# The last weighted sums of a two-layer transformer kernel: three of eight batches go to ScalarE and GpSimd, and results are loaded for two batches at a time

## The chip, the cores and the metric

The kernel runs on one core of a Trainium2 chip. The core has five engines that matter here: TensorE (PE), VectorE (DVE), ScalarE (ACT), GpSimd (POOL) and SyncE (SP), which issues most transfers. Each works through its own list of instructions in order; they wait for each other by semaphores. The metric is the device time of one execution in microseconds.

## The reference

The input x has 8 batches of 112 tokens with 256 features, and a context of 375 rows per batch. What is computed, with LN for a layer norm without weights:

```
x = x + attention0(LN(x), ctx)          # one head
x = x + experts0(LN(x))                 # 8 experts of 1024, top 2 after a Sinkhorn balance
x = x + attention1(LN(x), ctx)          # 16 heads of 16
x = x + experts1(LN(x))                 # 8 experts of 512, top 2 of a softmax

# the last line, token by token:
probs = softmax(x @ router.T);  w, sel = top_k(probs, 2)
out = w[0] * expert[sel[0]](x) + w[1] * expert[sel[1]](x)
```

The output is x after the last line, in float32, 8 x 112 x 256.

## The kernel before

`x` lies in SBUF as [112 tokens, 8 batches, 256]. Each expert layer works on tiles of 128 tokens that go to the same expert, 21 tiles (`TILES`). VectorE finds in `routing` which token goes to which place: the two weights of each token end up in `wtop` (layer, k, batch), a mask in `msk`, and the rows to gather and scatter in `gi` and `si`. GpSimd gathers the rows by indirect DMA (L506), TensorE, ScalarE and VectorE compute the tiles in phases (`experts`, `pipeline`), and the sums of each tile pile up in `yacc`. In the last phase GpSimd scatters each finished tile to the DRAM tensor `token_results` (L513, semaphore `sent`), where the results stand as 2 x 896 rows: first all results for k = 0, then for k = 1, each in the order batch, token.

What follows is the end of the layer. SP waits for all scatters and loads the results of one batch at a time into `yg` (`results_in`, L295), 112 tokens x 2 x 256, with a semaphore of its own for each batch (`gathered0` to `gathered7`). `yg` is a part of the weights' tensor `whi` under another name, so the profile calls the load `whi<-token_results`. VectorE then adds the two results to x with their weights (`combine`, L1374 and L1376), one instruction each. In layer 0 these sums are woven into the second attention, a batch at a time, where they also meet GpSimd's work for the queries (L457, L466, L472). In layer 1 nothing is left to weave them into: eight calls of `combine` stand at the end of VectorE's list (L1491), each counts up `x_done`, and SP stores two batches at a time to the output (L413) when `x_done` has reached their number, and waits for all stores at the very end. ScalarE, TensorE and GpSimd have nothing left to do then.

The order of the work is the order in which the instructions are written for each engine; nothing plans it. SP's queue of the end is: wait for `sent`, eight loads, then wait and store four times.

Of the kernel before, what the change touches and what calls it, by code (L numbers as in the profile page):

```python
# [5 lines left out]
ALU = mybir.AluOpType  # L6
# [8 lines left out]
B, T, D = 8, 112, 256  # L15
# [4 lines left out]
TOPK = 2  # L20
# [7 lines left out]
TILES = (NTOK * TOPK + E * (SLOTS - 1)) // SLOTS  # L28
# [10 lines left out]
NB = 4  # L39
SINK_ITERS, SINK_EPS = 20, 0.05  # L40
AHEAD = 3
SINK_SEGS = 3
SINK_TURNS = (SINK_ITERS - 2) // SINK_SEGS
assert SINK_SEGS * SINK_TURNS + 2 == SINK_ITERS
# [60 lines left out]
def build(nc, a):  # L105
    ctx = ExitStack()
    with ctx:
# [5 lines left out]
        def S(name):  # L113
            if name not in sems:
                sems[name] = ctx.enter_context(nc.semaphore(name))
            return sems[name]
# [6 lines left out]
        y_dram = nc.dram_tensor("token_results", [TOPK * NTOK + TILES * SLOTS, D], F32, kind="Internal").ap()  # L123
# [4 lines left out]
        x = sb("x", [T, B, D])  # L128
# [33 lines left out]
        carrier = sb("carrier", [T, 2 * NB, 1])  # L162
# [22 lines left out]
        wtop = sb("wtop", [T, 2, TOPK, B])  # L185
# [47 lines left out]
        yg = whi[0:T, 1, 0:2 * TOPK * B * D].bitcast(F32).rearrange("p (k b d) -> p k b d", k=TOPK, b=B)  # L233
# [57 lines left out]
        def results_in(eng, lay, b):  # L291

            if b == 0:
                eng.wait_ge(S("sent"), 16 * TILES * (lay + 1))
            eng.dma_start(yg[:, :, b, :], y_dram[0:TOPK * NTOK, :].rearrange("(k b t) d -> b t k d", k=TOPK, b=B)[b]  # L295
                          ).then_inc(S(f"gathered{b}"), 16)

        @block.sync
        def _(sp):
# [105 lines left out]
            with sp.Fori((PHASES[0] + 1) * E // 2, NPH * E // 2) as i:  # L405
                for v in range(2):
                    chunk_in(i * 2 + v, v, i * 2 + v - 1)
            for b in range(B):
                results_in(sp, 1, b)

            for b in range(0, B, 2):
                sp.wait_ge(S("x_done"), b + 2)
                sp.dma_start(a["out"][b:b + 2].rearrange("b t d -> t b d"), x[:, b:b + 2, :]  # L413
                             ).then_inc(S("out_done"), 16)
            sp.wait_ge(S("out_done"), 16 * B // 2)
# [2 lines left out]
        def _(pool):  # L418
# [56 lines left out]
            for lay in range(2):  # L475
                if lay == 0:
                    with pool.Fori(0, B // NB) as i:
                        for half in range(2):
                            for u in range(NB):
                                root(i * (2 * NB) + (half * NB + u + 1), u)  # L480
                    pool.wait_ge(S("la_ready"), B)
                    g(pool.memset(vst[:], 0.0))
                    pool.memset(vst[:].rearrange("p u (n w) -> p u n w", w=2 * DK)[:, :, :, DK], 1.0
                                ).then_inc(S("vst_ready"), 1)
                else:
                    pool.wait_ge(S("y_acc"), TILES * PHASES[0])
                    pool.memset(amax[:], 0.0).then_inc(S("amax_ready"), 1)
                    root1(0, 0)
                    q_halves(0, 0)
                    q_halves(0, 1)  # L490
                    root1(1, 0)
                    q_halves(1, 0)
                    q_halves(1, 1)
                    for b in range(B + 2):
                        if b + 2 < B:
                            root1(b + 2, 0)
                            q_halves(b + 2, 0)
                        if 0 <= b - 1 < B:
                            root1(b - 1, 1)
                        if b + 2 < B:  # L500
                            q_halves(b + 2, 1)

                pool.wait_ge(S("rows_known"), lay + 1)
                pool.wait_ge(S("xn_out"), 16 * (1 + B * lay))
                for s in range(TILES):
                    pool.indirect_dma_start(  # L506
                        out=yacc[:, s, :], out_offset=None, in_=xn_dram,
                        in_offset=bass.IndirectOffsetOnAxis(ap=gi[:, s:s + 1], axis=0)).then_inc(S(f"rows{s}"), 16)

                pool.wait_ge(S("tokens_known"), lay + 1)  # L510
                for s in range(TILES):
                    pool.wait_ge(S("y_acc"), TILES * (sum(PHASES[:lay + 1]) - 1) + s + 1)
                    pool.indirect_dma_start(  # L513
                        out=y_dram, out_offset=bass.IndirectOffsetOnAxis(ap=si[:, s:s + 1], axis=0),
                        in_=yacc[:, s, :], in_offset=None).then_inc(S("sent"), 16)

        def pipeline(A, X, Bf, Cf, extra=None):

# [380 lines left out]
        def _(act):  # L899
# [109 lines left out]
            def experts(lay):  # L1009
                def x_high(s):  # L1010
                    act.wait_ge(S("rows_turned"), lay * TILES + s + 1)
                    nc.scalar.copy(xThi[:, s, :, :].rearrange("p k n -> p (k n)"), pb[6 + s % 2][:, 0:KD * 128]
                                   ).then_inc(S("xT_hi"), 1)

                x_high(0)
                x_high(1)
                for p in range(PHASES[lay]):
                    ph = sum(PHASES[:lay]) + p
                    G = ph * TILES

                    def silu(s, par):
                        act.wait_ge(S("gu_ps"), s + (G + 1))
                        if s >= 2:
                            act.wait_ge(S("h_ready"), s + (G - 1))
                        elif G:
                            act.wait_ge(S("h_ready"), G)
                        nc.scalar.activation(sg[:, par, :], pb[par][:, 0:FC], ACT.Silu, scale=1.0 / WSCALE  # L1027
                                             ).then_inc(S("silu_ready"), 1)

                    def hT_high(s, par):  # L1030
                        act.wait_ge(S("hT_ps"), s + (G + 1))
                        if G or s >= 2:
                            act.wait_ge(S("y_ps"), s + (G - 1))
                        nc.scalar.copy(hThi[:, par, :, :].rearrange("p k n -> p (k n)"), pb[2 + par][:, 0:FC]  # L1034
                                       ).then_inc(S("hT_hi"), 1)

                    def split(i, v, half):
                        w_hi(((ph + 1) % 2, i * 2 + v), v, i + (ph + 1) * (E // 2), half)

                    def first_sum(s, par):  # L1040
                        act.wait_ge(S("y_ps"), s + (G + 1))
                        nc.scalar.mul(yacc[:, s, :], pb[4 + par][:, 0:D], 1.0 / WSCALE).then_inc(S("y_acc"), 1)

                    pipeline(silu, lambda s: None if p else x_high(s), hT_high,
                             lambda s, par: None if p else first_sum(s, par), split if ph + 1 < NPH else None)
# [45 lines left out]
                        unit(*unit_here(b, h - 1))  # L1091
            routing(1)
            experts(1)


        @block.vector
        def _(dve):
# [105 lines left out]
            def routing(lay):  # L1203
# [67 lines left out]
                for k, hot in enumerate((m1h, m2h)):  # L1271
                    top = rr[:] if lay == 0 else wtop[:, 1, k, :]
                    ch(nc.vector.tensor_reduce(top, pi[:], AX.X, ALU.max))
                    ch(nc.vector.tensor_tensor(tmp[:], pi[:], top.unsqueeze(2).to_broadcast([T, B, E]),
                                               ALU.is_equal))
                    ch(nc.vector.tensor_tensor(tmp[:], tmp[:], iota_e[:], ALU.mult))
                    ch(nc.vector.tensor_reduce(rl[:], tmp[:], AX.X, ALU.min))
                    ch(nc.vector.tensor_tensor(hot[:], iota_e[:], over_e(rl), ALU.is_equal))
                    if k == 0:
                        ch(nc.vector.scalar_tensor_tensor(pi[:], hot[:], -2.0, pi[:], ALU.mult, ALU.add))  # L1280
                nc.vector.tensor_tensor(msk[:], m1h[:], m2h[:], ALU.add).then_inc(S("mask_ready"), 1)
                dve.wait_ge(S("rank_ps"), lay + 1)
                ch(nc.vector.tensor_copy(cl[:], pb[3][0:T, 0:E]))
# [86 lines left out]

            def combine(lay, b):

                dve.wait_ge(S(f"gathered{b}"), 16 * (lay + 1))
                ch(nc.vector.scalar_tensor_tensor(x[:, b, :], yg[:, 0, b, :], wtop[:, lay, 0, b:b + 1],  # L1374
                                                  x[:, b, :], ALU.mult, ALU.add))
                ins = nc.vector.scalar_tensor_tensor(x[:, b, :], yg[:, 1, b, :], wtop[:, lay, 1, b:b + 1],  # L1376
                                                     x[:, b, :], ALU.mult, ALU.add)
                if lay == 0:
                    ch(ins)
                else:  # L1380
                    ins.then_inc(S("x_done"), 1)
# [107 lines left out]
            routing(1)  # L1489
            experts(1)  # L1490
            for b in range(B):  # L1491
                combine(1, b)


# [70 lines left out]
```

## Time and profile before

| | |
|---|---|
| median of 3 runs | 701.98 us (700.47 to 702.91) |
| the profiled execution | 705.11 us |
| its span, first to last instruction | 703.4 us |
| PE busy | 555.7 us (79% of the span) |
| DVE busy | 446.8 us (64%) |
| ACT busy | 306.6 us (44%) |
| POOL busy | 146.8 us (21%) |
| granted TensorE clock, mean | 0.84 |

All times of rows are microseconds from the start of the span, and the durations come from the one profiled execution, which was 3.1 us longer than the median of the runs. A row of a timeline has the start, the duration, the engine, the line, the operation and its tiles; in brackets stands how long the engine was idle before it and what ended this. Rows of the queue of an engine have a q behind its name (SPq). "Busy" counts an instruction that waits for something after it was started as busy.

### The profile page before, as it was taken

What the parts mean: (1) busy time and instruction counts of PE and PEld (TensorE: products, weight loads), DVE (VectorE), ACT (ScalarE), POOL (GpSimd) and SP (SyncE); (2) the same over time, 40 slices, a digit from 0 to 9 for tenths busy, and PEclk for the clock granted to TensorE, in tenths of its full rate; (3) what the DMA queues carried; (4) which work ended last, traced back from release to release, by engine and by line L of the source; (5) the groups of instructions that cost most, each with busy time, mean ns of one, the idle gap of its engine ahead of it and who ended that gap; (6) DMA issues with size and microseconds to landing.
All of it is one profiled execution on the core that took longest, in us unless ns stands there. A gap on an engine that the chain in (4) does not pass through costs nothing.

```text
span 703.4 us, 13541 instructions
## 1 busy us (share of the span) xinstructions
PE 555.7 (79%) x4057; PEld 388.3 (55%) x4057; DVE 446.8 (64%) x1205; ACT 306.6 (44%) x726; POOL 146.8 (21%) x171
## 2 busy tenths in 40 slices
PE   3857668784399999999995699898898516999990
PEld 2646554343266666666663477676676313665660
DVE  1584845565177688788785456878877273775454
ACT  0433445452287655554552024434445304784230
POOL 2011020001720000000465222222221007301441
PEclk9975655556599999999998557989999857999996
DMA  9461414456654344345363921312222023730116
GB/s 232 154 217 50 177 53 159 144 174 194 216 135 147 118 140 138 129 138 179 128 220 118 206 81 34 97 52 87 88 89 85 17 87 98 201 131 16 61 61 180
DMA packets 34078, 88.47 MB, mean 126 GB/s; under 512 B 4648, under 2 KB 21744, under 8 KB 33856
## 3 DMA queue, kind: packets, MB, share of 16 engines
q1 hardware_dynamic: 29984, 76.63, 34.6%
q0 software_dynamic: 4032, 11.02, 5.2%
q8 instruction: 38, 0.62, 0.4%
q14 instruction: 24, 0.20, 0.1%
HBM read 68.62 MB, written 20.55 MB: 127 GB/s over the span
## 4 chain that ended last, share of the span: by engine, by line
PE 64%; DVE 19%; issue 7%; DMA 4%; ACT 4%; POOL 1%; SPq 1%; DVEq 0%; ACTq 0%; POOLq 0%
PE bank L726 23%; PE bank L749 11%; PE bank L802 6%; DVE region L1454 5%; PE bank L737 4%; PE bank L630 2%; PE bank L866 2%; PE bank L698 1%; DMA region<-normal_rows,gi 1%; PE bank L840 1%; PE bank L591 1%; PE bank L822 1%; PE bank L851 1%; PE bank L580 1%; PE bank L653 1%
## 5 line engine op out<-in xcount | busy, mean ns | idle before, releaser
L726 PE MATMUL bank<-whi,region 128*128 x504 | 172.1, 384 | 1.2 <-DVE region L1331 1.2
L1149 DVE SCALAR_TENSOR_TENSOR wlo<-stage,whi 128x768 f16<-128x768 f32 (+1 forms) x96 | 91.3, 958 | 20.5 <-ACT whi L913 20.1
L726 PE MATMUL bank<-wlo,region 128*128 x252 | 96.7, 384 | 0.0
L1027 ACT ACTIVATE sg<-bank 128x256 f32<-128x256 f32 x126 | 48.3, 383 | 105.0 <-PE bank L726 104.4
L513 POOL DMA_INDIRECT token_results<-region,si x42 | 48.4, 1153 | 216.8 <-DVE region L1362 215.6
L1348 DVE SCALAR_TENSOR_TENSOR hh<-bank,sg 128x256 f32<-128x256 f32 x126 | 53.3, 423 | 60.5 <-ACT sg L1027 54.1
L1070 ACT ACTIVATE region<-bank 125x336 f32<-125x336 f32 x128 | 54.9, 453 | 80.5 <-PE bank L851 78.7
L913 ACT ACTIVATE whi<-stage 128x768 f16<-128x768 f32 (+1 forms) x96 | 80.4, 846 | 10.7 <-DMA stage<-in_wst 10.7
L726 PEld LDWEIGHTS bank<-whi,region 128*128 128x128 f16 x504 | 49.8, 99 | 49.6 <-issue 4.0
L749 PE MATMUL bank<-whi,hThi 128*128 x252 | 68.8, 273 | 1.1 <-DVE hTlo L1354 0.9
L1454 DVE TENSOR_REDUCE region<-bank 112x1 f32<-112x375 f32 x128 | 65.1, 539 | 7.2 <-PE bank L840 6.6
L749 PE MATMUL bank<-whi,hTlo 128*128 x252 | 68.7, 273 | 0.0
L749 PE MATMUL bank<-wlo,hThi 128*128 x252 | 68.7, 273 | 0.0
L506 POOL DMA_INDIRECT region<-normal_rows,gi x42 | 40.8, 972 | 106.3 <-DVE gi L1323 94.1
L1354 DVE TENSOR_TENSOR hTlo<-bank,hThi 128x256 f16<-128x256 f32 x126 | 52.4, 416 | 2.3 <-ACT hThi L1034 2.3
L840 PE MATMUL bank<-wlo,region 64*112 64x375 f16 x128 | 41.6, 395 | 12.6 <-DVE region L1454 12.2
L737 PE MATMUL bank<-ident,hh 128*128 128x128 f32 x252 | 48.4, 274 | 1.1 <-DVE hh L1348 0.9
L1034 ACT CAST hThi<-bank 128x256 f16<-128x256 f32 x126 | 47.2, 374 | 3.9 <-PE bank L737 3.9
L737 PEld LDWEIGHTS bank<-ident,hh 128*128 128x128 f32 x252 | 33.9, 141 | 19.0 <-DVE hh L1348 2.8
L802 PE MATMUL bank<-xnT,wq 128*128 128x112 f32 x256 | 41.0, 328 | 1.7 <-DVE upd L1441 1.3
L851 PE MATMUL bank<-region,wlo 64*125 64x112 f16 x384 | 41.0, 239 | 1.2 <-ACT region L1070 1.1
L802 PEld LDWEIGHTS bank<-xnT,wq 128*128 128x128 f32 x256 | 38.3, 238 | 4.8 <-DVE upd L1441 2.4
(235 smaller groups left out, 901.3 us busy)
## 6 DMA issues: line engine op xcount, KB each, us to landing
stage<-in_wst SPq DMA_DIRECT2D x48, 768.0 KB, 4.0
values<-region SPq DMA_DIRECT2D x8, 750.0 KB
wlo<-keys SPq DMA_DIRECT2D x8, 750.0 KB, 10.9
region<-values SPq DMA_DIRECT2D x8, 750.0 KB
keys<-region SPq DMA_DIRECT2D x24, 187.5 KB
whi<-token_results SPq DMA_DIRECT2D x16, 224.0 KB, 5.3
region<-in_ctxT SPq DMA_DIRECT2D x8, 187.5 KB
region<-in_ctxN SPq DMA_DIRECT2D x8, 187.5 KB
```

The lines of the kernel that those rows point to most:

```text
L513: pool.indirect_dma_start(out=y_dram, out_offset=bass.IndirectOffsetOnAxis(ap=si[:, s:s + 1], axis=0), in_=yacc[:, s, :], in_offset=None). ...
L726: last = pe.matmul(pb[par][:, :], st[:, s, k, :], mvg[:, w, ds(off + k * 2 * FC, 2 * FC)], start=(n == 0), stop=(n == 3 * KD - 1))
L737: last = pe.transpose(pb[2 + par][:, k * 128:(k + 1) * 128], hh[:, par, k * 128:(k + 1) * 128], ident[:])
L749: last = pe.matmul(pb[4 + par][:, 0:D], st[:, par, k, :], mvg[:, w, ds(off + KD * 2 * FC + k * D, D)], start=(n == 0), stop=(n == 3 * (FC ...
L802: last = pe.matmul(w[:, m * T:(m + 1) * T], wq1[:, k, at_:at_ + 128], xnT[:, 0, k, :], start=(k == 0), stop=(k == 1))
L840: pe.matmul(pb[n % 3][0:T, 0:KEYS], qpk[r:r + 64, b % 3, g, :], kpk[r:r + 64, b % 3, g, :], start=True, stop=True).then_inc(S("ss_ps"), 1)
L913: nc.scalar.mul(whi[:, c[0], ds(c[1] * EW + half * (EW // 2), EW // 2)], stage[:, v, half * (EW // 2):(half + 1) * (EW // 2)], WSCALE).the ...
L1070: nc.scalar.activation(eT[:, n % (2 * HP), :], pb[3 + n % 2][0:KC, 0:NKC * T], ACT.Exp, scale=DK ** -0.5).then_inc(S("e_ready"), 1)
L1149: nc.vector.scalar_tensor_tensor(wlo[:, w, at], stage[:, v, half * (EW // 2):(half + 1) * (EW // 2)], WSCALE, whi[:, w, at], ALU.mult, ALU ...
L1348: nc.vector.scalar_tensor_tensor(hh[:, par, :], pb[par][:, FC:2 * FC], 1.0 / WSCALE, sg[:, par, :], ALU.mult, ALU.mult).then_inc(S("h_read ...
L1354: nc.vector.tensor_tensor(hTlo[:, par, :, :].rearrange("p k n -> p (k n)"), pb[2 + par][:, 0:FC], hThi[:, par, :, :].rearrange("p k n -> p ...
L1454: nc.vector.tensor_reduce(amax[:, half, g, at:at + 1], pb[n % 3][0:T, 0:KEYS], AX.X, ALU.max).then_inc(S("max_ready"), 1)
```

## The change

In layer 1 the results are loaded for two batches with one DMA for each k: eight DMAs of two batches and one k in place of eight of one batch and both k. They have four new semaphores, `last_in0`, `last_in2`, `last_in4` and `last_in6`, each raised by two DMAs. The sums of batches 2, 3 and 7 (`LAST_POOL`) leave VectorE: ScalarE multiplies the two results of such a batch by their weights, in place in `yg`, and GpSimd adds them to x, one after the other, the second after the first has completed. SP's stores wait for `x_done` and for GpSimd's `x_done_pool`, each counted up to the batches of the pair. As ScalarE needs `wtop` of layer 1, VectorE tells it by a small fill in `routing(1)` that raises `weights_known`. Layer 0 is as it was.

```
+LAST_POOL = (2, 3, 7)

 SP, at its end:
-            for b in range(B):
-                results_in(sp, 1, b)
-
+            sp.wait_ge(S("sent"), 16 * TILES * 2)
             for b in range(0, B, 2):
-                sp.wait_ge(S("x_done"), b + 2)
+                for k in range(TOPK):
+                    sp.dma_start(yg[:, k, b:b + 2, :], y_dram[(k * B + b) * T:(k * B + b + 2) * T, :].rearrange(
+                        "(b t) d -> t b d", b=2)).then_inc(S(f"last_in{b}"), 16)
+
+            for b in range(0, B, 2):
+                for n in range(b, b + 2):
+                    sp.wait_ge(S("x_done_pool" if n in LAST_POOL else "x_done"),
+                               len([m for m in range(n + 1) if (m in LAST_POOL) == (n in LAST_POOL)]))
                 sp.dma_start(a["out"][b:b + 2].rearrange("b t d -> t b d"), x[:, b:b + 2, :]
                              ).then_inc(S("out_done"), 16)

 GpSimd, behind the last scatter (the loop stands behind the scatters of layer 1 only):
+            for b in LAST_POOL:
+                pool.wait_ge(S("weighted"), LAST_POOL.index(b) + 1)
+                g(pool.tensor_tensor(x[:, b, :], yg[:, 0, b, :], x[:, b, :], ALU.add))
+                pool.tensor_tensor(x[:, b, :], yg[:, 1, b, :], x[:, b, :], ALU.add).then_inc(S("x_done_pool"), 1)

 ScalarE, behind experts(1):
+            act.wait_ge(S("weights_known"), 1)
+            for b in LAST_POOL:
+                act.wait_ge(S(f"last_in{b - b % 2}"), 16 * TOPK)
+                for k in range(TOPK):
+                    ins = nc.scalar.mul(yg[:, k, b, :], yg[:, k, b, :], wtop[:, 1, k, b:b + 1])
+                ins.then_inc(S("weighted"), 1)

 VectorE, in routing:
+                if lay == 1:
+                    nc.vector.memset(carrier[:, 0, :], 0.0).then_inc(S("weights_known"), 1)
                 nc.vector.tensor_tensor(msk[:], m1h[:], m2h[:], ALU.add).then_inc(S("mask_ready"), 1)

 VectorE, in combine and at the end:
-                dve.wait_ge(S(f"gathered{b}"), 16 * (lay + 1))
+                if lay == 0:
+                    dve.wait_ge(S(f"gathered{b}"), 16)
+                else:
+                    dve.wait_ge(S(f"last_in{b - b % 2}"), 16 * TOPK)
...
             for b in range(B):
-                combine(1, b)
+                if b not in LAST_POOL:
+                    combine(1, b)
```

## Rows read from the trace of the kernel before

**Rows 1.** The page, part 4: shares of the chain that ended last, by engine.
```profile
PE 64%; DVE 19%; issue 7%; DMA 4%; ACT 4%; POOL 1%; SPq 1%; DVEq 0%; ACTq 0%; POOLq 0%
```
**Rows 2.** The chain in order of time, 686 to 704: start, duration, what.
```profile
691.55 4.34 DMA whi<-token_results
...
700.14 0.48 DVE x L1376
```
**Rows 3.** Timeline of 686 to 704: start, duration, engine, line, operation.
```profile
693.02 0.48 DVE L1374 SCALAR_TENSOR_TENSOR x<-whi,wtop,x 112x256 f32<-112x256 f32 x1 [5.96 <-DMA whi<-token_results]
...
693.94 0.48 DVE L1374 SCALAR_TENSOR_TENSOR x<-whi,wtop,x 112x256 f32<-112x256 f32 x1
```
**Rows 4.** Line 295: landing of loads 2 and 3, 4 and 5, 6 and 7, all.
```profile
DMA to landing us min/median/max: 3.1/3.4/3.6
...
DMA to landing us min/median/max: 4.3/4.4/4.5
...
DMA to landing us min/median/max: 5.2/5.3/5.4
...
L295 SPq DMA_DIRECT2D whi<-token_results x8: 344/457/459, 690.2 to 693.6; - x8
...
DMA to landing us min/median/max: 2.8/4.4/5.5
```
**Rows 5.** Line 413, the four stores: issue in ns, starts; time to landing.
```profile
L413 SPq DMA_DIRECT2D out_x<-x x4: 317/320/323, 695.0 to 700.7; - x4
...
DMA to landing us min/median/max: 2.3/2.8/4.4
```
**Rows 6.** A stretch: length, busy by engine, clock, DMA share, GB/s at the end.
```profile
691.50:699.00 7.50, 0.00 (x0) 0.00 (x0) 5.70 (x13) 0.00 (x0) 0.00 (x0) 0.50 0.99 289
```
**Rows 7.** Groups of ScalarE by form: busy us, mean ns of one.
```profile
L1042 ACT ACTIVATE region<-bank 128x256 f32<-128x256 f32 x42 | 16.1, 383 | 8.8 <-PE bank L749 8.8
L930 ACT ACTIVATE region<-bank,nb 112x375 f32<-112x375 f32 x8 | 4.6, 573 | 4.0 <-DVE nb L1174 4.0
L907 ACT COPY xn<-xnb 112x256 f32 x8 | 3.4, 421 | 0.0
L1027 ACT ACT_TABLE_LOAD x2 | 2.6, 1283 | 0.0
```
**Rows 8.** GpSimd: groups by form, then two operations of the timeline.
```profile
L424 POOL MEMSET mhalf<- 112x1 f32 x1 | 0.1, 98 | 0.0
...
L457 POOL TENSOR_TENSOR rstd<-vare,mhalf x16: 547/549/732, 388.0 to 559.9; 112x1 f32<-112x1 f32 x16
...
394.88 0.93 POOL L466 TENSOR_TENSOR region<-region,lowrow 128x448 f16<-128x448 f32 x1 [6.17 <-DVE region L1424]
395.89 1.03 POOL L472 TENSOR_TENSOR region<-region 128x448 f16<-128x448 f32 x1
```
**Rows 9.** Lines 1374 and 1444 in the second attention: ns min/median/max.
```profile
L1374 DVE SCALAR_TENSOR_TENSOR x<-whi,wtop,x x6: 477/864/867, 417.1 to 509.5; 112x256 f32<-112x256 f32 x6
...
L1444 DVE TENSOR_TENSOR x<-x,upd x8: 425/954/957, 447.3 to 558.5; 112x256 f32<-112x256 f32 x8
```
**Rows 10.** Timeline, two places: VectorE and GpSimd side by side.
```profile
387.81 0.47 DVE L1374 SCALAR_TENSOR_TENSOR x<-whi,wtop,x 112x256 f32<-112x256 f32 x1
387.98 0.73 POOL L457 TENSOR_TENSOR rstd<-vare,mhalf 112x1 f32<-112x1 f32 x1 [5.16 <-DVE vare L1400]
...
509.06 1.03 POOL L472 TENSOR_TENSOR region<-region 128x448 f16<-128x448 f32 x1
509.51 0.86 DVE L1374 SCALAR_TENSOR_TENSOR x<-whi,wtop,x 112x256 f32<-112x256 f32 x1
```
**Rows 11.** Timeline of the routing: two VectorE operations with two SBUF tensors.
```profile
573.11 0.23 DVE L1302 TENSOR_TENSOR tmp<-slotv,m2h 112x64 f32<-112x64 f32 x1
...
573.62 0.53 DVE L1305 TENSOR_TENSOR region<-sf,tgrid 112x352 f32<-112x352 f32 x1
```
**Rows 12.** Line 1113, VectorE's fill of one column.
```profile
L1113 DVE MEMSET carrier<- x64: 59/59/59, 15.6 to 559.5; 112x1 f32 x64
```

## The prediction

> **What bounds the kernel now.** I read the page first. Its chain that ended last gives 64% of the span to PE and 19% to VectorE [rows 1]; nothing of that is touched except at the very end and at one point of the routing. So the second view is the chain in order of time over the last 20 us [rows 2]: the landing of the last scatter lets SP issue the loads of the results, the fourth load, issued at 691.55, is 4.34 us on its way, and behind it VectorE adds without a pause until 700.62 (700.14 and 0.48). VectorE takes the chain over only at 695.9: until then the loads set the pace. The timeline [rows 3] has the sums from 693.02 on, the next batch's from 693.94, 0.92 to 0.93 later. The four stores leave from 695.0 to 700.7 [rows 5].
>
> Third, the loads one by one [rows 4]. They are issued about 0.5 us apart and take 2.8, 3.1, 3.6, 4.3, 4.5, 5.2, 5.4 and 5.5 us to land, so they land at about 692.96, 693.66, 694.65, 695.89, 696.55, 697.76, 698.5 and 699.1. Every further one lands later after its issue: the queue is full. The stretch of 691.5 to 699 [rows 6] says the same: DMA share 0.99, 289 GB/s. So the last batch's data are there only at 699.1, while VectorE ends at 700.62. **However much work VectorE gives away, the gain can't exceed what lies between 699.1 plus one batch's sums (0.93) and 700.62, some 0.6 us, unless the loads themselves land earlier.** That number rules the case.
>
> **The change part by part.**
>
> Loads. Eight loads of 224 KB before and after; two of them (k = 0, 1) now bring batches b and b+1. Batch 0 must wait for the second load, 693.66 and not 692.96: VectorE starts 0.7 us later, at 693.72. The pairs are complete at 693.66, 695.89, 697.76 and 699.1, if a load keeps its price. The nearest row of the new shape is the store, its mirror: issue 0.32 us against 0.457, landing 2.3 to 4.4 [rows 5]. As the engines are full, I take no gain from it (bounds: nothing, or 0.5 us, 2.8 against 2.3). The first store, issued 0.7 later, and the second, which now comes after the loads, stand less in their way: between 691.5 and 699.0 some 7.5 x 289 = 2167 thousand bytes moved, of which loads are 1835 (8 x 224 KB), so at most 0.33 MB or 1.15 us of stores were among them. Most of it is the first store, which is still there. I leave the landings as they are and keep the 1.15 for the low end.
>
> VectorE. It keeps batches 0, 1, 4, 5, 6: ten sums for sixteen. Six sums of 0.48 go, but b4 can't start before 697.82, since its loads land at 697.76; without any hindrance b4, b5, b6 end at 697.82 + 3 x 0.93 = 700.6. What is removed was mostly cover for waiting.
>
> ScalarE, two products for each of batches 2, 3, 7. No row has this form. An SBUF to SBUF copy of 112x256 took 0.420, a product from PSUM with a constant 0.383, an exponential with a pointer bias over 375 columns 0.573 [rows 7]: bounds 0.38 and 0.57, I take 0.50, the copy's row and a little for the pointer. So b2 is weighted at 695.95 + 1.0 = 696.95, b3 at 697.95, b7 at 699.13 + 1.0 = 700.13. ScalarE is idle there. In the experts its products (L1042, L913) stand between the silus of L1027, and that line has two table loads for 126 silus [rows 7], so a product needs none; were one needed after all, it would cost up to 1.28, once, ahead of b2.
>
> GpSimd, two sums for each. The nearest rows are its operations over 448 columns, 0.93 and 1.03 [rows 8]. All of it by the column is 1.03 x 256/448 = 0.59; with a fixed part as small as that of its fills (0.098 for one column) it is 0.63; with the 0.55 of the one-column operation as the fixed part, 0.83; the upper bound is the row itself, 1.03. I take 0.62, and 0.08 between two that wait on each other (394.88 + 0.93 to 395.89 [rows 8]). For this the Trainium skill (GPSIMD Engine Reference, section 3.1 Elementwise — side-by-side cycle accounting) gives about 2.6 cycles per element for a two-input sum at 1.2 GHz. By that it would be an estimated 0.55 us and its dispatch, and the end would move by under 0.4.
>
> The two side by side. Here the trace speaks against the change. VectorE's sums of this form, and the sum of L1444, both with two SBUF tensors, took 0.48 and 0.43 alone, but 0.864 and 0.954 in the median over the attention [rows 9]. The pieces show why: VectorE's sum of 509.51 ended at 510.37, 0.28 after GpSimd's operation of 509.06 (1.03 too) [rows 10]. A VectorE sum that meets a GpSimd operation with two SBUF tensors waits for it. The other way too: a GpSimd operation of 387.98 took 0.73, not 0.55, beside VectorE's sum of 387.81 to 388.28; its delay of 0.18 lets it begin at 388.16, 0.12 before that sum's end. Reading itself takes VectorE about 0.27 for 256 columns: 352 take 0.53 and 64 take 0.23 [rows 11], 1.05 ns a column. An end 0.28 behind GpSimd's, less 0.12 and 0.27, means that GpSimd's reads end 0.11 or so before its own end. So of 0.48 VectorE holds the shared reading for 0.27 (some 0.08 before it, 0.13 behind), of 0.62 GpSimd for 0.46 (0.05 before, 0.11 behind). I let the two alternate, one sum each per 0.73 us, where VectorE alone needs 0.46.
>
> Step by step: GpSimd b2 696.98 to 698.30 (its second reads until 698.19). VectorE b4 is ready at 697.89, reads 698.19 to 698.46. GpSimd b3 first to 698.92, VectorE to 699.19, GpSimd b3 second to 699.65 and ends at 699.76: the store of pair 2, 3 leaves SP at 699.8, where VectorE had these two batches done before 697.0 (four batches of 0.93 to 0.97 from 693.02). VectorE b5 reads to 699.92, its second to 700.42 (ends 700.55, store of pair 4, 5 at 700.6). GpSimd b7, weighted at 700.13, reads 700.42 to 700.88; VectorE b6 to 701.15; GpSimd b7 second to 701.61, ends 701.72; VectorE b6 second to 701.88, ends 702.01. The last store leaves at 702.05 where it left at 700.7 [rows 5]: **+1.35 us**. Its landing stays 2.3: the store before it is 1.4 us ahead, and 224 KB at 289 GB/s take 0.8.
>
> New waits. On SP, stores are in order: pair 4, 5 waits behind pair 2, 3, but that one goes first anyway (699.8, 700.6). On POOL nothing follows the sums. On ScalarE nothing follows either, and the weights are known from the routing on, some 128 us before.
>
> Routing. One more VectorE fill of 0.059 [rows 12] ahead of the mask; everything from the routing on waits for the mask, so +0.06 at full price. The layer 0 loads are unchanged.
>
> Sum: 1.35 + 0.06 = +1.4. The profiled execution took 705.11 us, 703.4 of it span; it would take 706.5. The median of the three runs is 701.98, 3.1 under the profiled one, so the time is **703.4 us**.
>
> **Rivals.**
> A: nothing is lost to the shared reading, or the loads land earlier than I let them. For it: VectorE's sums are short and find gaps; two stores are out of the loads' way. Against: rows 9 and 10. Then b7 sets the end: 700.13 + 0.04 + 0.62 + 0.08 + 0.62 = 701.49, +0.8, with the fill 702.9. With the loads 1.15 us earlier as well it is -0.3, so 701.7.
> B: each holds the other off for the whole operation. Then one round is 0.62 + 0.28 = 0.90: VectorE ends b4 at 699.48, GpSimd its b7 at 701.90, VectorE b6 at 702.69, +2.0, with the fill 704.05. Against it: the 0.73 of 387.98 would have been 0.85. A rule of the Trainium skill goes this way (SBUF — State Buffer, section Who interferes with whom): the shared port pair is locked for the full instruction and whoever comes second fully blocks. By that rule the time is the 704.05 of this rival; rows 10 agree that the second one blocks, and the 0.73 speaks for a shorter hold.
> C, the other side: a GpSimd sum costs as much as its 448-column row, 1.03. A round is then 0.87 + 0.27 = 1.14, six sums end at 703.7, the last store is 3.05 later, so 705.1. For it: I don't know GpSimd's fixed part, and its one-column power took 0.55. Against it: a fill of one column took 0.1, so the fixed part can be small. It decides from 0.85 us a sum, where the last sum ends at 702.8 and the whole is +2.1.
> D: the paired loads travel much better than the old ones (store 2.3, load 2.8) and VectorE's relief shows. All loads at 289 GB/s without a store among them are there at about 697.9; then 1.04 for ScalarE and 1.32 for GpSimd give 700.3, -0.4, so 701.6. More than that can't come out of this stretch.
>
> **How the numbers follow.** Forecast (alternation, +0.9 to +1.9) 0.46; A 0.22; B 0.12; C 0.13; D 0.07. Under 0.3%, 2.1 us, no measurement of this kernel tells a change from none: its three runs are 2.4 us apart. Slower by more: nearly all of C, half of B, a little of the forecast by spread, 0.21. Faster by more: no mechanism reaches it; spread on A and D gives 0.08. The rest, 0.71, is no change. Range 700.9 to 705.2: below A and D with half the runs' spread, above C. The likeliest case's own range is 702.9 to 703.9.
>
> **What would show it.** Stores leaving at about 695.7, 699.8, 700.6 and 702; VectorE's b4 to b6 sums at 0.7 and not 0.48; GpSimd's sums at 0.6 to 0.75; ScalarE's products at 0.5; a VectorE wait of about 2 us for the loads of pair 4, 5. I am wrong if the last pair's loads land before 698 or after 700, if VectorE's sums stay at 0.48 beside GpSimd's, if a table load stands before the products, or if anything ahead of 690 moves by more than 0.1 us.

## The result: 0.9% slower

The changed kernel takes 709.15 us (median of 20 runs, 705.01 to 715.43), the kernel before in the same runs 702.93 us (median of 20, 700.38 to 710.06). The ratio is 1.0092, 95% interval 1.0068 to 1.0116: slower, by some 6.2 to 6.5 us. The forecast was 703.4, range 700.9 to 705.2. The time lies outside.

| | before | after |
|---|---|---|
| span of the profiled execution | 703.4 us | 710.7 us |
| mean granted TensorE clock | 0.84 | 0.839 |
| first load of the results issued | 690.16 | 691.13 |
| last store issued | 700.7 | 703.8 |
| last store landed | 703.0 | 706.4 |
| end | 703.4 | 710.7 |
| from the first load's issue to the end | 13.24 us | 19.57 us |

Ahead of the first load the two differ by 1.0 us; in the experiments below this point lies anywhere from 686.6 to 692.2, also in kernels with the same code up to there, and it moves with nothing that was changed. So all comparisons of profiles are made from the first load's issue on, which I call the tail: 13.24 us before, 19.57 after, +6.3. That is the size of the whole measured loss. Each tail is read from the one profiled execution of its kernel.

The timeline of the tail after (start, duration, engine, line, operation, in brackets the idle time before and what ended it) is the counterpart of [rows 3]:

```profile
691.13 3.85 SPq L413 DMA_DIRECT2D whi<-token_results  x8
694.76 0.48 DVE L1396 SCALAR_TENSOR_TENSOR x<-whi,wtop,x 112x256 f32<-112x256 f32 x1 [6.76 <-DMA whi<-token_results]
...
697.32 1.70 ACT L1109 ACTIVATE whi<-whi,wtop 112x256 f32<-112x256 f32 x4 [11.20 <-DMA whi<-token_results]
698.31 0.72 POOL L525 TENSOR_TENSOR x<-whi,x 112x256 f32<-112x256 f32 x1 [8.63 <-ACT whi L1109]
698.96 0.48 DVE L1396 SCALAR_TENSOR_TENSOR x<-whi,wtop,x 112x256 f32<-112x256 f32 x1 [2.28 <-DMA whi<-token_results]
699.11 0.92 POOL L526 TENSOR_TENSOR x<-whi,x 112x256 f32<-112x256 f32 x1
699.48 0.83 DVE L1398 SCALAR_TENSOR_TENSOR x<-whi,wtop,x 112x256 f32<-112x256 f32 x1
699.99 0.90 POOL L525 TENSOR_TENSOR x<-whi,x 112x256 f32<-112x256 f32 x1
700.24 0.94 DVE L1396 SCALAR_TENSOR_TENSOR x<-whi,wtop,x 112x256 f32<-112x256 f32 x1
...
702.70 0.79 POOL L526 TENSOR_TENSOR x<-whi,x 112x256 f32<-112x256 f32 x1
702.94 0.83 DVE L1398 SCALAR_TENSOR_TENSOR x<-whi,wtop,x 112x256 f32<-112x256 f32 x1
```

Until 699 it looks much as forecast. VectorE waits 2.28 us for the loads of the third pair. From 699.1 on GpSimd and VectorE alternate, a sum each in 0.86 to 0.87 us (from the VectorE sum of 699.48, which ends at 700.31, to that of 702.94, which ends at 703.77, it is four rounds in 3.46), where VectorE alone needs 0.46. VectorE's sums take 0.83 and 0.94 instead of 0.48, as the rows of the attention had shown [rows 9].

But the last sum ends at 703.77 and the span at 710.7. Two views show what lies between. The waits of SP's queue in the changed kernel, from 690 on (who waited for what, us in total, times, longest):

```profile
SPq L418 <- POOL x L526: 5.5, 2, 4.7
SPq L109 <- PEq L109: 4.0, 1, 4.0
SPq L109 <- DMA out_x<-x: 2.3, 1, 2.3
```

Behind the landing of the last store, SP waits another 4.0 us at line 109, the line with which the program's block is entered and left; before, this wait was 0.2 us. The view names TensorE's queue, which has had nothing to do since 687.6. The rows of that line itself, from the view by source line (here with the queues' own instructions: count, duration in ns, start), tell another story. The kernel before, where it is line 107:

```profile
L107 POOLq DRAIN  x1: 8557/8557/8557, 687.1 to 687.1; - x1
L107 DVEq DRAIN  x1: 526/526/526, 700.2 to 700.2; - x1
L107 SPq DRAIN  x1: 7/7/7, 703.1 to 703.1; - x1
```

and the changed kernel:

```profile
L109 PEldq DRAIN  x1: 502/502/502, 687.1 to 687.1; - x1
L109 POOLq DRAIN  x1: 7772/7772/7772, 702.7 to 702.7; - x1
L109 DVEq DRAIN  x1: 868/868/868, 703.0 to 703.0; - x1
L109 SPq DRAIN  x1: 7/7/7, 706.6 to 706.6; - x1
L109 SPq EVENT_SEMAPHORE  x1: 17/17/17, 710.6 to 710.6; - x1
```

Each engine ends with a row DRAIN, which ends behind the last operation of that engine, and then meets the others: their last rows of this line all stand at 710.6 in the changed kernel. I call that row the engine's drain. GpSimd's lasts 8.56 us before and 7.77 after, and in both it ends 7.0 us behind GpSimd's last operation: 688.72 to 695.66 before, 703.49 to 710.47 after. Before, these 7.0 us lay beside loads, sums and stores and ended 7.3 us ahead of the last landing. After, they begin when the last sum is done, and the end waits for them.

### The profile page after: what moved, and what is told of

Its sections match the earlier page's. It is cut to its first block, busy times and chain, and to the rows that moved or that the text cites. A ratio compares the mean times of both kernels' runs of the same rounds, so it can differ in the third digit from the quotient of the medians.

```text
span 710.7 us, 13553 instructions
## 1 busy us (share of the span) xinstructions
PE 553.9 (78%) x4057; PEld 386.5 (54%) x4057; DVE 445.6 (63%) x1200; ACT 308.8 (43%) x732; POOL 153.2 (22%) x177
## 4 chain that ended last, share of the span: by engine, by line
PE 62%; DVE 19%; issue 7%; DMA 5%; ACT 4%; POOL 1%; SPq 1%; DVEq 0%; ACTq 0%
PE bank L737 23%; PE bank L760 10%; PE bank L813 6%; DVE region L1476 5%; PE bank L748 4%; PE bank L641 2%; PE bank L877 2%; DMA region<-normal_rows,gi 2%; PE bank L709 1%; PE bank L851 1%; PE bank L664 1%; PE bank L833 1%; PE bank L862 1%; DMA whi<-token_results 1%; PE bank L591 1%
## 5 line engine op out<-in xcount | busy, mean ns | idle before, releaser
L924 ACT ACTIVATE whi<-stage 128x768 f16<-128x768 f32 (+1 forms) x96 | 80.4, 846 | 10.7 <-DMA stage<-in_wst 10.7
```

The source lines that it names most:

```text
L924: nc.scalar.mul(whi[:, c[0], ds(c[1] * EW + half * (EW // 2), EW // 2)], stage[:, v, half * (EW // 2):(half + 1) * (EW // 2)], WSCALE).the ...
```

## The experiments

Theory T: the end waits for GpSimd's drain, and it costs what it costs only because GpSimd now works last. Its rivals: R, the 4.0 us belong to TensorE's queue, as the wait names it; and, for the rest, that the products, the sums or the loads are what costs. All ratios are to the kernel before, timed together with the run.

**The block left without GpSimd's drain** (changed kernel; the program waits for its scatters and its stores by semaphores anyway):

```
-        block = ctx.enter_context(nc.Block())
+        block = ctx.enter_context(nc.Block(no_gpsimd_drain=True))
```

> The changed kernel, but the engines leave the program's block without GpSimd's own drain. Theory T (the end waits for GpSimd's drain, which lasts until 7.0 us after GpSimd's last operation: 688.72 to 695.66 before, 703.49 to 710.47 after): the end falls back to the landing of the last store, 2.4 us later than before by the two traces (last store issued 12.67 us after the first load instead of 10.54, landing 2.6 instead of 2.3), so a ratio of 1.003 to 1.004 to the kernel before, and 4 us under the changed kernel. Rival R (the 4.0 us that SP waits at the end belong to TensorE's queue, as the waits name it): nothing changes, ratio 1.009.

Measured: ratio 1.0022 (0.9991 to 1.0052), a little under the 1.003 expected, span 705.9, tail 690.22 to 705.9 = 15.7 us. SP's last waits:

```profile
SPq L109 <- DMA out_x<-x: 2.3, 1, 2.3
SPq L418 <- DVE x L1398: 1.8, 1, 1.8
SPq L420 <- DVE x L1398: 0.2, 1, 0.2
SPq L109 <- PEq L109: 0.2, 1, 0.2
```

The 4.0 us are 0.2 again, and the line of the block has no DRAIN row of GpSimd any more. R falls: TensorE's code is the same in both.

**The kernel before with one late fill on GpSimd**, the opposite test (behind the last scatter):

```
                         in_=yacc[:, s, :], in_offset=None).then_inc(S("sent"), 16)
+            pool.wait_ge(S("x_done"), 8)
+            pool.memset(vz[:, 0:1], 0.0)
```

> The kernel before, and behind its last scatter GpSimd waits until VectorE has done all eight batches and then fills one column of a tile that nobody reads any more. Nothing else is changed. Theory T: the drain is now counted from about 700.8, so the span ends at about 707.9 instead of 703.4, +4.4 us, ratio 1.006. Rival R, and every theory that puts the loss on the sums, the loads or the products: 0.

Measured: ratio 1.008 (1.0047 to 1.0112) where 1.006 was expected, span 707.9, tail 689.79 to 707.9 = 18.1 us. The fill in the timeline, and the drain behind it in the view by source line:

```profile
700.59 0.10 POOL L517 MEMSET vz<- 128x1 f32 x1 [12.25 <-DVE x L1378]
```
```profile
L107 POOLq DRAIN  x1: 7050/7050/7050, 700.6 to 700.6; - x1
```

A fill of 0.1 us at the wrong place makes the tail 4.9 us longer, with all sums, loads and stores as before and no products. With the run above it shows the drain as the cause from both sides.

**Batch 0 alone on ScalarE and GpSimd:**

```
-LAST_POOL = (2, 3, 7)
+LAST_POOL = (0,)
```

> The changed kernel with batch 0 alone on ScalarE and GpSimd, instead of batches 2, 3 and 7. Theory T: GpSimd's last sum ends some 2.5 us behind the second load, 5.5 us or so before VectorE's last, so its drain ends 7 us later, about 0 to 1 us behind the last store's landing: ratio 1.000 to 1.002. If instead any work on GpSimd at the end costs several us wherever it stands: 1.006 or more.

Measured: ratio 1.0025 (0.9996 to 1.0053), just above what was expected, span 702.0, tail 687.12 to 702.0 = 14.9 us. GpSimd's last sum ends at 693.86, and its drain in the view by source line is

```profile
L109 POOLq DRAIN  x1: 7710/7710/7710, 693.1 to 693.1; - x1
```

It ends at 700.8, 0.8 us ahead of the last store's landing (699.3 + 2.3 = 701.6), and SP's wait behind that landing is 0.2. For the drain it is the place of GpSimd's last work that counts, not its being there. The 1.6 us by which this tail is longer than 13.24 are no drain: VectorE got the first pair 1.3 us later than it had batch 0 before (691.29 - 687.12 = 4.17 against 2.86), and waited another 1.21 us for the second.

**Products on ScalarE, their sums on VectorE** (SP's stores wait for `x_done` alone again):

```
-            for b in LAST_POOL:
-                pool.wait_ge(S("weighted"), LAST_POOL.index(b) + 1)
...
+                else:
+                    dve.wait_ge(S("weighted"), LAST_POOL.index(b) + 1)
+                    ch(nc.vector.tensor_tensor(x[:, b, :], yg[:, 0, b, :], x[:, b, :], ALU.add))
+                    nc.vector.tensor_tensor(x[:, b, :], yg[:, 1, b, :], x[:, b, :], ALU.add).then_inc(S("x_done"), 1)
```

> The changed kernel with ScalarE's products of batches 2, 3 and 7, but their sums on VectorE, so that GpSimd does nothing behind the scatters. Theory T: drain hidden again, VectorE's sixteen operations take as long as before, so 0 to +0.7 us (the start waits for the second load): ratio 0.999 to 1.002. If the products or the paired loads are what costs: above 1.004.

Measured: ratio 1.003 (0.9998 to 1.0061), tail 686.81 to 701.9 = 15.1 us. The ratio is just above what was expected, the tail +1.9 where up to 0.7 was. So without late work on GpSimd most of the 6.3 us is gone, but not all. The timeline:

```profile
686.81 3.85 SPq L413 DMA_DIRECT2D whi<-token_results  x8
...
693.01 1.70 ACT L1103 ACTIVATE whi<-whi,wtop 112x256 f32<-112x256 f32 x4 [11.21 <-DMA whi<-token_results]
693.95 0.42 DVE L1512 TENSOR_TENSOR x<-whi,x 112x256 f32<-112x256 f32 x1 [1.25 <-ACT whi L1103]
```

VectorE waits for the products of batch 2, which are ready 0.94 us behind the landing of their pair. The interval of the ratio holds 1, so the times alone can't tell that this costs anything.

**The paired loads alone:**

```
-LAST_POOL = (2, 3, 7)
+LAST_POOL = ()
...
-                if lay == 1:
-                    nc.vector.memset(carrier[:, 0, :], 0.0).then_inc(S("weights_known"), 1)
```

> Of the change only the loads of two batches at a time; VectorE does all eight batches as before, ScalarE and GpSimd nothing. Theory T: VectorE begins behind the second load, 0.7 us later, and ends 0.7 to 0.9 us later, since its sixteen sums follow without a pause; the drain stays hidden. From the first load's issue to the end 14.0 us instead of 13.24, ratio 1.001. If the pairs travel better than the single ones: 13.2 or less.

Measured: ratio 1.0011 (0.9973 to 1.0049), tail 687.34 to 701.5 = 14.2 us. The first sum began 3.54 us behind the first load's issue (before 693.02 - 690.16 = 2.86), +0.68 as forecast; a further 0.37 of waiting stood ahead of the second pair:

```profile
690.88 0.48 DVE L1387 SCALAR_TENSOR_TENSOR x<-whi,wtop,x 112x256 f32<-112x256 f32 x1 [6.66 <-DMA whi<-token_results]
...
693.18 0.48 DVE L1387 SCALAR_TENSOR_TENSOR x<-whi,wtop,x 112x256 f32<-112x256 f32 x1 [0.37 <-DMA whi<-token_results]
```

So the tail with the paired loads alone is 0.9 us longer. The 0.37 are not their doing alone: the kernel before with the late fill, whose loads are the old ones, waited 0.37 us ahead of batch 2 too, and against its last sum, which ended 10.7 us behind the first load's issue, that of this kernel (11.4) is 0.7 later.

The kernel above with the products has 0.9 us more, 15.1 against 14.2. Its second pair was there 6.20 us behind the first load's issue (693.01 - 686.81), here after 5.84 (693.18 - 687.34): 0.36. The two products ahead of VectorE's sum are 0.94, and the sums behind them take 0.36 less, as six of them are 0.42 and not 0.48. The landing of the second pair differs among the profiles of kernels with the same paired loads, from 5.8 to 6.4 us behind the first load's issue. So differences of half a microsecond between two tails say nothing of the change.

**One more drain on GpSimd, between its last scatter and its first sum.** What makes the drain long? Either it is long each time, or it clears something up once.

```
+            pool.drain()
             for b in LAST_POOL:
                 pool.wait_ge(S("weighted"), LAST_POOL.index(b) + 1)
```

> The changed kernel with one more drain on GpSimd, between its last scatter and its first sum. Theory T1 (a drain of GpSimd costs 7.0 us every time, whatever is outstanding): both drains are long; the first ends about 7 us behind the last scatter, before the first sum is ready, and the end is where it was in the changed kernel, 19.5 us behind the first load's issue, the second drain ending 7.0 us after the last sum. Theory T2 (it clears up after the 84 indirect transfers, once): the first is long, the second under 1 us, and the end is 4 us earlier, 15.6 us behind the first load's issue.

Measured: 705.6 of span, tail 689.63 to 705.6 = 16.0 us. The first drain (line 523) and the last:

```profile
L523 POOLq DRAIN  x1: 8563/8563/8563, 686.6 to 686.6; - x1
...
L109 POOLq DRAIN  x1: 889/889/889, 701.4 to 701.4; - x1
```

The first takes the 8.56 us while GpSimd has nothing else to do, and the second is over within 0.1 us behind the last sum (701.44 + 0.79 = 702.23, and 701.4 + 0.89 = 702.3). T2: it is paid once. The same kernel, timed:

> The changed kernel with one more drain on GpSimd between its last scatter and its first sum, timed. By the profile the end stands 2.4 to 2.7 us later than before (15.97 us behind the first load's issue, 13.24 before), so a ratio of 1.003 to 1.004; the changed kernel has 1.009. If the drain itself costs time elsewhere: 1.009.

Measured: ratio 1.0028 (0.9995 to 1.006), tail 692.17 to 708.0 = 15.8 us. The ratio is what was expected or a little less. One line gives back most of the loss: two thirds by the ratios (1.0092 and 1.0028), 3.6 to 3.7 of 6.3 us by the tails.

**What the length goes by.** Four small kernels that compute nothing of the reference: a copy of x to the output, and 0, 1, 21 or 84 indirect transfers on GpSimd ahead of a fill (cut; where the second "..." stands, GpSimd waits for all transfers):

```
            for n in range(GATHERS):
...
                pool.indirect_dma_start(
                    out=rows[:, n % 4, :], out_offset=None, in_=a["x"].rearrange("b t d -> (b t) d"),
                    in_offset=bass.IndirectOffsetOnAxis(ap=gi[:, 0:1], axis=0)).then_inc(S(f"rows{n % 4}"), 16)
...
            pool.memset(last[:], 0.0)
```

> A kernel of its own that copies x to the output through SBUF and lets GpSimd fill one column once x has landed; no indirect transfer. It computes nothing of the reference. T1: the drain at the end ends 7.0 us after the fill. T2: under 1 us after it.

> As the kernel with the fill alone, and one indirect transfer of 128 rows on GpSimd ahead of the fill, waited for. T1: 7.0 us as without it. T2, if the price goes with the number of transfers: well under 7; if any indirect transfer at all is what makes the drain long: 7.

> The small kernel with 84 indirect transfers of 128 rows on GpSimd ahead of the fill, all waited for: as many as the whole kernel has (42 gathers and 42 scatters). It computes nothing of the reference. T3 (the drain costs about 0.083 us for each indirect transfer that GpSimd has issued since its last drain: 7.0/84; the fill alone had a drain of 0.16 and one transfer 0.26): 7.0 us, 6.5 to 7.5. T4 (the long drain comes from something else in the big kernel, not from the number of transfers): under 1 us.

> The same with 21 indirect transfers. T3: 0.16 + 21 x 0.083 = 1.9 us. If the price is a step and not a slope: 0.2 or 7.

Measured: GpSimd's drain at line 14, in the order 0, 1, 21, 84 transfers, each line from the view by source line of its own kernel.

```profile
L14 POOLq DRAIN  x1: 164/164/164, 6.5 to 6.5; - x1
```
```profile
L14 POOLq DRAIN  x1: 258/258/258, 6.6 to 6.6; - x1
```
```profile
L14 POOLq DRAIN  x1: 1900/1900/1900, 30.0 to 30.0; - x1
```
```profile
L14 POOLq DRAIN  x1: 7045/7045/7045, 108.8 to 108.8; - x1
```

It is a straight line: (7.045 - 0.164)/84 = 0.082 us for each transfer, (1.900 - 0.164)/21 = 0.083, and 0.258 - 0.164 = 0.094 for one alone. All transfers had landed by then, since the fill stood behind waits for all of them. The big kernel has 42 gathers and 42 scatters, 84, and 7.05 us in the run with the late fill. T3 holds, T4 falls. In the small kernels the time before the drain grows with the number of transfers as well, to 30.0 and 108.8 us; but the big kernel, with 84 after 700 us, has the same 7.05, so it is the number that counts. All these transfers have 128 rows; whether the price goes by the transfer or by its rows was not tried.

**GpSimd alone.** The kernel with two drains, but the results of batches 4 to 6 are not added at all; VectorE does a fill in place of their sums:

```
+                if b < 2:
+                    combine(1, b)
+                elif b not in LAST_POOL:
+                    dve.wait_ge(S(f"last_in{b - b % 2}"), 16 * TOPK)
+                    nc.vector.memset(carrier[:, b, :], 0.0).then_inc(S("x_done"), 1)
```

> The kernel with two drains, but VectorE leaves out its sums of batches 4, 5 and 6 (their results are not added), so that GpSimd sums alone from 697 on. If the blocking is what stretches both engines' sums: GpSimd's six sums all take 0.72, two in 1.52, and its last ends about 1.6 us behind the second product of batch 7. If 0.79 to 1.0 is GpSimd's own price with other data: they stay.

Measured, the first and the last of six:

```profile
694.00 0.72 POOL L526 TENSOR_TENSOR x<-whi,x 112x256 f32<-112x256 f32 x1 [8.88 <-ACT whi L1110]
...
697.76 0.72 POOL L527 TENSOR_TENSOR x<-whi,x 112x256 f32<-112x256 f32 x1
```

All six take 0.72, two in 1.51, and the tail is 686.57 to 701.6 = 15.0 us against 15.8 and 16.0 with VectorE's sums beside them. So the 0.78 to 1.00 of the other kernels are the blocking, and it costs 0.8 to 1.0 us of the end. What this kernel still loses against 13.24 is argued and not shown by a run: the second pair landed 6.4 us behind the first load's issue, two products took another 0.95, and six sums in a row then took GpSimd 4.48, 1.5 for each batch, until 11.9, where VectorE was done at 10.5 before.

## Why the prediction was wrong

The step that failed is one sentence of the new waits: "On POOL nothing follows the sums." The drain follows. It is not in the code and not among the groups by busy time, since it belongs to the queue, but the trace of the kernel before had it, 8.56 us from 687.1, in the rows of the line that opens the block (107), which none of its arguments uses. With it the sum is simple: GpSimd's last sum, forecast to end at 701.72, plus 7.0 is 708.7, against 703.4 for the end before, +5.3 and no longer +1.4. That alone leads out of the range, and the measured +6.2 to 6.5 is near it; what is missing is for the most part the size of a round, below.

Step by step:

- **The bound of the gain, 0.6 us.** What it rests on held: the last pair's loads were there 9.1 us behind the first load's issue (694.5 + 5.7 - 691.13), before 8.9. They were not earlier: what rival A and rival D hoped for from the shifted stores did not come. That 0.6 us could be had was not tried by a run of its own.
- **The paired loads.** The delay of batch 0, 0.7 us, came out at 0.68 with the paired loads alone and at 0.77 in the changed kernel (694.76 - 691.13 = 3.63). That this moves the end was not in the sum, since b4 was to wait anyway; with all sums on VectorE the tail is 0.9 longer.
- **ScalarE's products.** Two in 0.91 where 1.0 was taken; no table load. Right.
- **GpSimd's sum.** Mis-sized: 0.72 alone where 0.62 was taken from a range of 0.59 to 1.03. With the two rows of 448 columns, 1.03 and 0.93, it gives 1.6 or 1.1 ns a column and so, as an estimate, a fixed part of 0.3 or 0.4 us, if the float16 output of the wider ones makes no difference. That is larger than the 0.1 of a fill and smaller than the 0.55 of the operation on one column. Two rows of the same form with different column counts would have been needed.
- **The alternation.** The mechanism was right, one sum each per round, its size was not: 0.865 us and not 0.73. With the true 0.72 the forecast's own model gives 0.56 + 0.27 = 0.83. Rival B, the lock for the whole operation, would give 0.72 + 0.28 = 1.00. The truth lies nearer to the shorter hold. By the Trainium skill (SBUF — State Buffer, section Who interferes with whom) a VectorE instruction with two SBUF inputs contends with a GpSimd one that reads SBUF. The traces agree: 0.48 alone, 0.83 to 0.95 here. The same section has the shared pair locked for the whole instruction. The traces do not bear that out: a round of 0.865 is less than the 1.00 that it would make.
- **The last store.** Forecast +1.35 us, measured from the first load's issue 703.8 - 691.13 = 12.7 against 10.5: +2.1. Five rounds or so at 0.13 more each are 0.7 of the 0.8 between the two. It landed in 2.6, not 2.3.
- **The fill in the routing.** It took 0.059 us as forecast; whether it moved the time by the 0.06 of the sum does not show beside the spread of the first load's issue.
- **The end.** Forecast at the store's landing, with the 0.2 us that SP waited behind it before; SP waited 4.0 us.

From the first load's issue the account is: before 13.24; paired loads +0.9 (14.2); the three batches on ScalarE and GpSimd +1.5 to 1.8 (15.7 without the drain, 15.8 and 16.0 with an early one), of which the blocking 0.8 to 1.0; the drain at the end +3.6 to 3.9 (19.57). The last item and the blocking are shown by runs that change nothing else; how the rest splits is known to half a microsecond or so, as the second pair's landing differs by that much among the profiles. The first two together would have been +2.4 to 2.8 us; of the two kernels that have them alone, the ratios 1.0022 and 1.0028 with intervals that hold 1 say no more than that it is near the least that can be told from nothing. Rival C, the slow side, had 705.1 and the wrong mechanism.

No run beats the kernel before, and no tail is under 13.24. What the change could win was bounded by the loads to some 0.6 us, by the forecast's estimate. All kernels with work taken off VectorE had the paired loads; the old loads with an early drain and fewer sums on VectorE were not tried.

## What to carry to other kernels

Ask for each engine what its queue does behind its last instruction, and read the rows of the line that opens the program's block before work is moved to the end of an engine that was idle there: an idle engine may be busy ending. When GpSimd has issued many indirect transfers, let it drain where it waits anyway, give it nothing late, or leave the drain out where the program waits for all its transfers itself. And before work is taken off the last engine in the chain, look when its data arrive: here six sums of 0.48 looked like 2.9 us, and by the arrival of the last loads no more than some 0.6 were to be had.

## What the runs showed of the hardware

- GpSimd's drain costs 0.083 us for each indirect transfer of 128 rows that it has issued, also when all have landed: 0.16, 0.26, 1.90 and 7.05 us for 0, 1, 21 and 84. A second drain behind it costs nothing more of that: it was over within 0.1 us behind GpSimd's last sum.
- A wait at the meeting of the engines can be put down to the wrong one: 4.0 us stood under TensorE's queue and went when GpSimd's drain did.
- A GpSimd sum of two 112x256 float32 tensors takes 0.72 us alone; beside VectorE's sums with two SBUF tensors both alternate, one of each in 0.865 us, GpSimd's at 0.78 to 1.00 and VectorE's, 0.48 alone, at 0.83 to 0.95.
